# Between the passes of a four-layer GNN kernel: output, layer norm, MLP, projection and stores per chunk of four tiles, in overlapped steps

## The diff under test

Layer norms no longer run over all nodes at once. `moments` takes, per tile, `bn_stats` (count, mean and scaled variance of the even and of the odd features) and joins the halves with a few operations on 128x4 elements; ACT takes the square root of four tiles; `scales` makes 1/root and -mean/root; and ACT, not DVE, normalizes, one Identity activation with scale and bias per tile (`normalize`). All stages are written out per chunk, so that the steps of neighbouring chunks stand interleaved in each engine's program. `stage_a`, `chunk_t`, `chunk_a`, `chunk_x2`, `chunk_u` and `chunk_v` get two buffers. The stores to `x3_table`, `y3_table` and the output go per chunk. POOL clears `acc` and `acc_odd` per chunk, as each is staged. The passes themselves are as they were.

```diff
+        def clear_staged(pool, staged, even=True):
+            for i in range(CHUNKS):
+                pool.wait_ge(staged, i + 1)
+                if even:
+                    nc.gpsimd.memset(acc[:, i * CP:(i + 1) * CP], 0.0)
+                last = nc.gpsimd.memset(acc_odd[:, i * CP:(i + 1) * CP], 0.0)
+            last.then_inc(zeroed, 1)
...
+        def square_root(act, name, i):
+            act.wait_ge(variance, nth[name, i])
+            nc.scalar.activation(stats[:, 1, tile_range(i)], stats[:, 1, tile_range(i)], ACT.Sqrt).then_inc(root, 1)
+        def normalize(act, name, i, v):
+            act.wait_ge(scaled, nth[name, i])
+            for t in range(i * CHUNK, (i + 1) * CHUNK):
+                last = nc.scalar.activation(v[:, t, :], v[:, t, :], ACT.Identity, bias=stats[:, 0, t:t + 1], scale=stats[:, 1, t:t + 1])
+            last.then_inc(normed, 1)
...
+        def mix_out_act(act):
...
+            turn_mixed(0)
+            for n in range(CHUNKS + 1):
+                if is_chunk(n - 1):
+                    normalize(act, "mix", n - 1, nodes)
+                    turn_normed(n - 1)
+                if is_chunk(n + 1):
+                    turn_mixed(n + 1)
+                if is_chunk(n):
+                    square_root(act, "mix", n)
+                if is_chunk(n - 1):
+                    hidden(n - 1)
...
+        def gated_out_act(act):
...
+            for n in range(CHUNKS + 3):
+                if is_chunk(n):
+                    square_root(act, "gated", n)
+                if is_chunk(n - 2):
+                    turn_joined(n - 2)
+                if is_chunk(n - 3):
+                    projections(n - 3)
+                if is_chunk(n - 1):
+                    square_root(act, "joined", n - 1)
+                if is_chunk(n):
+                    normalize(act, "gated", n, mix)
+                if is_chunk(n - 1):
+                    normalize(act, "joined", n - 1, nodes)
...
+        def attend_out_act(act):
+            for n in range(CHUNKS + 1):
+                if is_chunk(n):
+                    square_root(act, "attend", n)
+                if is_chunk(n - 1):
+                    act.wait_ge(M3["xt_ps"], n)
+                    copy_turned(acc[0:D, (n - 1) * CP:n * CP]).then_inc(M3["xt"], 1)
+                if is_chunk(n):
+                    normalize(act, "attend", n, nodes)
...
+        def mix_out_pe(pe):
...
+            for n in range(CHUNKS + 2):
+                if is_chunk(n + 2):
+                    turn_chunk_sums(pe, n + 2, O0, O0["whole"])
+                if is_chunk(n - 1):
+                    turn_normed(pe, K1, "mix", n - 1, 1)
+                if is_chunk(n + 1):
+                    turn_mixed(n + 1)
+                if is_chunk(n - 2):
+                    second(n - 2)
+                if is_chunk(n + 1):
+                    project_mixed(n + 1)
+                if is_chunk(n - 1):
+                    hidden(n - 1)
...
+        def gin_mid_pe(pe):
...
+            hidden(0)
+            for i in range(CHUNKS):
+                if is_chunk(i + 1):
+                    hidden(i + 1)
+                pe.wait_ge(M3["hid"], i + 1)
+                if i >= 2:
+                    pe.wait_ge(M3["proj"], i - 1)
+                for t in range(CHUNK):
+                    last = nc.tensor.matmul(chunk_v[i % 2][:, t, :], (chunk_h, chunk_l)[i % 2][:, t * P:(t + 1) * P], w_g2[:],
+                                            start=True, stop=True)
+                last.then_inc(M3["proj_ps"], 1)
...
+        def moments(link, v, i):
+            c = tile_range(i)
+            mean, var, half = stats[:, 0, c], stats[:, 1, c], halves[:, c, :]
+            for t in range(i * CHUNK, (i + 1) * CHUNK):
+                last = nc.vector.bn_stats(halves[:, t, :], v[:, t, :])
+            link(last)
+            nc.vector.tensor_tensor(mean, half[:, :, 1], half[:, :, 4], ALU.add)
+            nc.vector.tensor_tensor(var, half[:, :, 2], half[:, :, 5], ALU.add)
+            link(nc.vector.tensor_tensor(half[:, :, 0], half[:, :, 1], half[:, :, 4], ALU.subtract))
+            link(nc.vector.tensor_tensor(half[:, :, 0], half[:, :, 0], half[:, :, 0], ALU.mult))
+            link(nc.vector.scalar_tensor_tensor(var, half[:, :, 0], D / 4.0, var, ALU.mult, ALU.add))
             nc.vector.tensor_scalar(var, var, 1.0 / D, EPS, ALU.mult, ALU.add).then_inc(variance, 1)
+        def scales(dve, link, name, i):
+            dve.wait_ge(root, nth[name, i])
             link(nc.vector.reciprocal(var, var))
+            nc.vector.scalar_tensor_tensor(mean, mean, -0.5, var, ALU.mult, ALU.mult).then_inc(scaled, 1)
...
+            for n in range(CHUNKS + 3):                      # stage A on DVE
+                if is_chunk(n + 2):
+                    both_sums(dve, O0, n + 2)
+                if is_chunk(n + 1):
+                    mixed(n + 1)
+                if is_chunk(n - 2):
+                    leaky(n - 2)
+                if is_chunk(n):
+                    mixed_out(n)
+                if is_chunk(n - 3):
+                    message_table(n - 3)
+                if is_chunk(n):
+                    scales(dve, link, "mix", n)
...
+            for n in range(CHUNKS + 1):                      # stage B on DVE
+                if is_chunk(n):
+                    gated_out(n)
+                if is_chunk(n - 1):
+                    join_norms(n - 1)
+                if is_chunk(n):
+                    scales(dve, link, "gated", n)
+                if is_chunk(n + 2):
+                    both_sums(dve, O1, n + 2)
+                if is_chunk(n - 1):
+                    scales(dve, link, "joined", n - 1)
...
-            sp.wait_ge(M3["proj"], CHUNKS)
-            sp.dma_start(y3_table.rearrange("(t p) d -> p t d", p=P), mix).then_inc(stored, 16)
+            for i in range(CHUNKS):
+                sp.wait_ge(M3["proj"], i + 1)
+                sp.dma_start(y3_table.rearrange("(t p) d -> p t d", p=P)[:, tile_range(i), :], mix[:, tile_range(i), :]
+                             ).then_inc(stored, 16)
```

More of the change, by code:

```diff
@@ L217, in build_gnn @@
         zeroed = sem("zeroed")
+        scaled = sem("scaled")
         normed = sem("normed")
@@ L935, in body @@
                     pe.wait_ge(K["proj"], 2 * i)
[L936 to L938 removed]
+                project_chunk(K, w)
             loop_chunks(pe, body)
@@ L1280, in hidden @@
                 pe.wait_ge(M3["sum"], i + 1)
-                if not is_first(i):
-                    pe.wait_ge(M3["hid"], i)
-                nc.tensor.matmul(chunk_u, w_g1[:], chunk_t, start=True, stop=True).then_inc(M3["hid_ps"], 1)
-            def body(i):
+                if i >= 2:
+                    pe.wait_ge(M3["hid"], i - 1)
+                nc.tensor.matmul(chunk_u[i % 2], w_g1[:], chunk_t[i % 2], start=True, stop=True).then_inc(M3["hid_ps"], 1)
+            hidden(0)
+            for i in range(CHUNKS):
                 if is_chunk(i + 1):
@@ L1337, in quotients @@
-        def quotients(dve, O, sums, i, first, to, eps):
-            if not first:
+        def quotients(dve, O, sums, i, to, eps):
+            if i >= 1:
                 dve.wait_ge(O["mixed_ps"] if O is O0 else O["mixed"], i)
@@ new lines, in gated_out, with join_norms @@
+                moments(link, mix, i)
+            def join_norms(i):
+                c = tile_range(i)
+                dve.wait_ge(normed, nth["gated", i])
+                link(nc.vector.tensor_tensor(mix[:, c, :], mix[:, c, :], gamma[:].unsqueeze(1).to_broadcast([P, CHUNK, D]), ALU.mult))
+                link(nc.vector.tensor_tensor(mix[:, c, :], mix[:, c, :], beta[:].unsqueeze(1).to_broadcast([P, CHUNK, D]), ALU.add))
+                link(nc.vector.tensor_tensor(nodes[:, c, :], nodes[:, c, :], mix[:, c, :], ALU.add))
+                moments(link, nodes, i)
@@ new lines, in attend_out @@
+                dve.wait_ge(O2["mixed"], i + 1)
+                link(nc.vector.tensor_tensor(nodes[:, c, :], nodes[:, c, :], mix[:, c, :], ALU.add))
+                moments(link, nodes, i)
+            dve.wait_ge(C0["added"], GROUP * GROUPS)
+            both_sums(dve, O2, 0)
+            both_sums(dve, O2, 1)
+            for n in range(CHUNKS):
+                attend_out(n)
+                if is_chunk(n + 2):
+                    both_sums(dve, O2, n + 2)
+                scales(dve, link, "attend", n)
@@ L1976, in gin_out @@
             def gin_out(i):
+                c = tile_range(i)
                 dve.wait_ge(O3["acc_ps"], i + 1)
-                nc.vector.tensor_tensor(nodes[:, tiles(i), :], nodes[:, tiles(i), :], chunk_a[:, :, 0:D], ALU.add).then_inc(O3["added"], 1)
-            loop_sums(dve, G1, O3, gin_out)
-            dve.wait_ge(O3["added"], CHUNKS)
-            layer_norm(dve, nodes[:], link, True)
+                nc.vector.tensor_tensor(nodes[:, c, :], nodes[:, c, :], chunk_a[i % 2][:, :, 0:D], ALU.add).then_inc(O3["added"], 1)
+                dve.wait_ge(O3["added"], i + 1)
```

(9 more changed lines are left out.)

374 lines of the change are left out of this document (174 added, 200 removed).

## The computation

```python
x = _layernorm(x + _L0_gnn_ref(x, Wq, Wk, Wv, Wo, src, dst))          # attention per edge, then @ Wo
x = _layernorm(x + _L1_gnn_ref(x, edge_attr_32, ...))                 # x_t = mlp2(x); sum of x_t[src] * mlp2(edge_attr)
x = _layernorm(x + _L2_gnn_ref(x, edge_attr_64, Wq, Wk, We, Wv, ...)) # attention with edge features
x = _layernorm(x + _L3_gnn_ref(x, W1, b1, W2, b2, edge_index))        # relu(agg(x) @ W1 + b1), agg again, @ W2 + b2
```

## Baseline

| | |
|---|---|
| median of 3 runs | 10235.62 us (10232.75 to 10238.06) |
| profiled execution, its own time | 10229.5 us |
| its span | 10227.7 us |
| busy, share of the span | PE 76%, DVE 67%, POOL 70%, ACT 29% |
| mean granted TensorE clock | 0.852 of full speed |

### Profiler output for the unedited kernel

The page is one execution under the profiler, slowest core; times in us unless marked ns, Lnnn a source line. Parts: engine busy times, 40 slices in busy tenths (PEclk is TensorE's granted clock), DMA queues, the critical chain, the costliest instruction groups (busy, mean ns, idle before and its releaser), DMA issues.

```text
span 10227.7 us, 208348 instructions
## 1 busy us (share of the span) xinstructions
PE 7799.2 (76%) x62828; PEld 6996.3 (68%) x62828; DVE 6894.5 (67%) x16446; ACT 2993.8 (29%) x3702; POOL 7173.9 (70%) x7560
## 2 busy tenths in 40 slices
PE   6877787757888888757766777588888878888886
PEld 5776676645666666546666666577777757777775
DVE  4777777756777777655556656677777757777776
ACT  2222222211111111111111111255555535555553
POOL 5777777744777777647777777577777757777775
PEclk6677767766999999968899888799999979999998
DMA  4333333311222222134444444211111111111111
GB/s 111 79 80 80 79 80 80 80 45 31 46 48 46 48 46 48 34 79 103 104 103 104 105 103 104 60 37 37 37 35 37 37 28 36 36 37 37 35 37 29
DMA packets 1226976, 618.83 MB, mean 61 GB/s; under 512 B 1067169, under 2 KB 1095795, under 8 KB 1226116
## 3 DMA queue, kind: packets, MB, share of 16 engines
q0 software_dynamic: 241248, 352.27, 13.6%
q1 hardware_dynamic: 984996, 257.15, 11.2%
HBM read 587.74 MB, written 24.85 MB: 60 GB/s over the span
## 4 chain that ended last, share of the span: by engine, by line
POOL 62%; issue 23%; PE 7%; DVE 3%; DMA 3%; ACT 1%; DVEq 0%; SPq 0%; ACTq 0%; POOLq 0%
POOL work L667 24%; POOL work L692 24%; POOL work L644 14%; DMA work<-kv_table,src_idx 2%; PE psum L970 1%; PE psum L937 1%; PE psum L991 1%; PE psum L1255 1%; PE psum L944 1%; PE psum L1056 1%; PE psum L914 1%; ACT big L761 1%; DVE psum L1394 0%; DVE big L1396 0%; PE psum L950 0%
## 5 line engine op out<-in xcount | busy, mean ns | idle before, releaser
L692 POOL DMA_INDIRECT work<-kv_table,src_idx x3224 | 3042.2, 944 | 1216.3 <-issue 1005.2
L1368 DVE TENSOR_TENSOR acc<-acc,psum 64x128 f32 (+1 forms) x4040 | 1135.4, 281 | 1067.9 <-PE psum L970 882.1
L644 POOL DMA_INDIRECT work<-xt_table,src_idx x1487 | 1408.5, 947 | 544.6 <-issue 452.9
L1255 PE MATMUL psum<-big 128*128 128x192 bf16 x18918 | 1681.6, 251 | 0.0
L1255 PEld LDWEIGHTS psum<-big 128*128 128x128 bf16 x18918 | 1595.6, 100 | 85.6 <-issue 78.3
L667 POOL DMA_INDIRECT work<-x_table,src_idx x1387 | 1311.6, 946 | 452.5 <-issue 420.5
L667 POOL DMA_INDIRECT work<-y_table,src_idx x1387 | 1317.4, 950 | 430.7 <-issue 422.1
L970 PE MATMUL psum<-onehot,work 128*64 128x128 f32 x6464 | 930.1, 306 | 540.8 <-DMA work<-y_table,src_idx 191.5
L1350 DVE TENSOR_TENSOR onehot<-psum,dst_rel 128x1024 f32<-128x1024 f32 x1010 | 1223.7, 1212 | 106.8 <-issue 68.7
L970 PEld LDWEIGHTS psum<-onehot,work 128*64 128x64 f32 x6464 | 821.1, 155 | 623.0 <-issue 428.7
L1368 DVE TENSOR_TENSOR big<-big,psum 64x128 f32 (+1 forms) x4040 | 1136.5, 281 | 20.2 <-DVE acc L1368 20.2
(11 more groups left out here) (250 smaller groups left out, 9599.3 us busy)
## 6 DMA issues: line engine op xcount, KB each, us to landing
work<-q_table SPq DMA_DIRECT2D x3232, 32.0 KB
work<-kv_table,src_idx POOLq DMA_INDIRECT x3224
edge_in<-in_edge_attr_dram SPq DMA_DIRECT2D x201, 256.0 KB
onehot_t<-code_line SPq DMA_DIRECT2D x50, 576.0 KB
edge_in<-in_edge_attr_dram SPq DMA_DIRECT2D x201, 128.0 KB
work<-xt_table,src_idx POOLq DMA_INDIRECT x1487
work<-x_table,src_idx POOLq DMA_INDIRECT x1387
work<-y_table,src_idx POOLq DMA_INDIRECT x1387
```

Source lines behind the costliest of these rows:

```text
L644: pool.indirect_dma_start(gin_rows[:, g % 4, k, :], None, xt_table, bass.IndirectOffsetOnAxis(src_idx[:, t:t + 1], 0)).then_inc(row_gather ...
L692: pool.indirect_dma_start(gathered_rows(u, width)[:, k, :], None, table, bass.IndirectOffsetOnAxis(src_idx[:, t:t + 1], 0)).then_inc(C["ga ...
L1255: mm = nc.tensor.matmul(dense_ps[:, q // 2, q % 2, :], slot(t, s)[:, q * P:(q + 1) * P], parts_of[:, t, :], start=False, stop=t == BLOCKS ...
L1368: nc.vector.tensor_tensor(to, to, of(k)[0:width, 0:P], ALU.add).then_inc(C["added"], 1)
```

## Measured

Faster: a run takes 1.3% less time than it did.

The changed kernel takes **10098.35 us** (median of 4 runs, 10097.01 to 10102.02) against 10234.19 us for the kernel before, run beside it (10232.27 to 10238.06). The ratio is 0.9867, 95% interval 0.9852 to 0.9882: 1.3% faster. The forecast was 10101, so the total is right to 3 us. It was not right stage by stage: A saved 13.5 us less than forecast, and B, C and E together 16 us more.

A forecast was written before the change was run, and what follows sets the result against it. The prediction took the time as the sum of gather-bound passes and five stages. Stage savings of 134.3 us from the profiled 10229.5 leave 10095.2; with the median 6.1 above that execution, 10101 us, range 10050 to 10150.

The forecast's parts named there:

- A: Stage ahead of the gated pass: PE sets a step of 8.4 us, DVE's 5.6 hidden behind it; 33.5 us saved.
- B: Stage behind the gated pass: DVE sets a step of 6.65 us, ACT and PE under it; 53.1 us saved.
- C: Third stage: DVE sets a step of 4.2 us; 12.9 us saved, 10.0 with 3.0 charged for a gather meeting.
- E: Last stage: a step of 3.17 us and a shorter wait for the output's store; 15.1 us saved.
- What bounds the kernel: Whole kernel: passes last as long as POOL's gathers, so time saved in the stages comes off the end in full.
- such a ring: Rival, engine program order: each step waits for the whole of the last, making about 10400 us; 0.3 in 10.
- the moments are dear: Rival in B, C and E: moments costs 1.0 us more; 10164 at worst, about 10135 at half; 2 in 10.
- D: Fourth stage: PE alone sets a step of 3.76 us; 25.6 us saved, 22.6 with 3.0 for a gather meeting.
- Stores and meetings: C and D: per-chunk stores save 7.4 us each; one more gather held by a DVE add costs 3.0 each.
- it doesn't reach the passes: Rival: passes don't hang on POOL's first gathers, so only E would count; 10216 us; 0.2 in 10.
- The clock: A and D: PE stays at 0.50; the rival that it rises to the upper level gave 10049 us, 1.5 in 10.

The follow-up runs named there:

- a_table: Changed kernel with DVE's message_table of three chunks back moved ahead of leaky and mixed_out in stage A: 10086.58 us, ratio 0.9853.
- whole_stores: Changed kernel with the stores to x3_table and y3_table put back to one transfer each after the last chunk: 10109.37 us, ratio 0.9877.
- d_warm: Changed kernel with 240 unused bf16 matmuls on PE just ahead of stage D's first product: 10101.14 us, one run.
- d_fill: Changed kernel with 88 unused bf16 matmuls in PE's idle time at the first gin pass's end, ahead of D: 10088.88 us, ratio 0.984.
- a_fill: Changed kernel with message_table and normalize moved up in A, plus 96 unused bf16 matmuls on PE ahead of A: 10090.05 us, ratio 0.9841.
- all_four: Changed kernel with message_table and normalize moved up in A, 96 unused matmuls ahead of A and 88 ahead of D: 10044.73 us, ratio 0.9814.
- a_norm: Changed kernel with ACT's normalize moved up in stage A, ahead of hidden of the chunk before: 10103.5 us, ratio 0.9869.
- a_held: all_four with 120 matmuls in place of 96 ahead of A, 10 behind its first turning, 16 per full step: 10028.43 us, ratio 0.9797.

## Afterwards

### Why the prediction was right, and where it was not

*What bounds the kernel.* Right. The gated pass kept its length from gather to gather (1860.5 before, 1860.6 after), and every stage's saving reached the end.

*A* is the step that failed: "DVE per step: ... = 5.6, so DVE is hidden behind PE". The sum was fair (DVE is busy 63.6 of A's 129.2 us), but a sum doesn't say where in an in-order program the operation stands that another engine waits for. `message_table` behind `moments` cost 0.97 of the 1.10 by which the step exceeded 8.4 (a_table: 8.53); what the other 0.13 is, with a `normalize` 0.43 dearer than forecast in it, I haven't taken apart. From the first w_1n to the last, A took 108.1 where the forecast had 84 + 12.2 = 96.2: 11.9 of the 13.5 missing. The prediction had the rule for this, "I followed the waits of A and B over two steps and found none that closes such a ring", and had missed this one: it does not lock the steps, but it does close.

*B, C, E.* The mechanism was right (DVE sets the step) and the prices too high: `moments` 1.47 for 1.7, `scales` 0.28 for 0.36, `both_sums` 0.60 for 0.65. B's step has two moments and two scales: 0.67 less, twelve times, 8 us, of which 6.3 remain after its ends. C: 0.43, E: 0.37 per step, 5 and 4 us. The rival "the moments are dear" had the wrong sign: operations over 128x4 that don't depend on each other follow at 0.08 us.

*D.* Right: 3.90 for 3.76. The product with w_g2 adds 1.90, not the 1.76 that the earlier trace rows shows for the like product when a transpose follows it.

*Stores and meetings.* Right, and confirmed by whole_stores. The issue of 39 stores in place of 3 shows in no stage. The rival "it doesn't reach the passes" was priced wrongly: with E's 15.1 alone the time is 10220.5, not 10216.

*The clock.* It stayed at 0.50, as forecast, but my reason, that the same products had run at 0.50 before, says nothing on whether they need to. In D the level that PE comes in with decides (d_warm, d_fill); in A it doesn't, as a_fill and all_four show.

*The sum.* -13.5 in A, -1.2 in D, +6.3, +5.1 and +4.4 in B, C and E, and -4.3 in the passes: the errors cancel to 3 us. The range was kept by this as much as by its terms.

### What to carry to other kernels

For every operation that another engine waits for, ask what stands ahead of it on its own engine and what that in turn waits for; follow this until it closes, also for an engine that is idle nearly half of the time. When two waits lie in one step, removing the larger alone can bring nothing (a_norm), so try them together. And look at the granted clock at the entrance of a PE-bound stage: where it has fallen in a pause ahead of it, matmuls without use, put into that pause, can be worth nearly half of the stage (D: 23 of 54 us). Where PE has holes within the stage too, this alone brings little (A: 4.2 us in a_fill, 0.9 in all_four).

### What was not expected of the hardware

In D, PE at 0.50 stayed there through 51.4 us with 50.28 busy, on f32 products, and the same products ran at 1.00 for 26.9 us when the 88 bf16 matmuls had carried the level to them. The Trainium skill, TensorE: Matmul & The Clock Gate, "Part 1: The HAM clock gate", has it that the throttled level is the default and that sustained activity releases it; D's row does not agree, and d_warm's bf16 matmuls do. No run here shows what it is in the two kinds of work that differs. It isn't f32 alone: in a_fill the clock rose to 1.00 at 2327.96, in the middle of A's f32 products, with PE busy without a hole since 2306.34; in D, busy nearly throughout as well, it didn't rise. In A the level was lost behind holes of 2.25 and 0.84 us at the first products, and kept with none over 0.66 until A's last steps (a_held).

A small DVE operation with one input in SBUF was held for the whole of POOL's memset (5.35 us under 5.65), and beside a memset of 0.53 it takes 0.23 in place of 0.17: the price follows the size of the memset. The Trainium skill, SBUF — State Buffer, "SBUF: two separate sides", calls the pair of ports that GpSimd and VectorE share an exclusive lock; the trace agrees with 5.35 under 5.65.
